# The high and low parts of x times y made from the residual by ScalarE and VectorE, without GpSimd's product

### What does this kernel compute?

```python
# x: (128, 128, 512), cond: (128, 512); 16 heads of 32
qkv = x @ c_attn_w + c_attn_b                       # causal attention with one more key and value
k = concat([cond @ uk_w.T + uk_b, k_word])          # from cond, 129 keys
v = concat([cond @ uv_w.T + uv_b, v_word])
attn = softmax(where(causal, q @ k.T / sqrt(32), -10000) + mask)
x = x + (attn @ v) @ c_proj_w + c_proj_b            # first residual
w = weight / sqrt(512) * cond[:, None, :]           # modulated 512x512 product per batch
w = w * rsqrt(sum(w * w, axis=2, keepdims=True) + 1e-8)
E = x.reshape(b, 512, 128)                          # the rows of x read as another shape
x = x + einsum('boi,bil->bol', w, E).reshape(b, 128, 512)
```

### Which lines change?

POOL no longer makes yx. ACT makes yx_hi chunk by chunk from xb with the scale as a per-partition operand, four instructions of 128x128 for each batch, and the first batch's stand ahead of the next keys' high part. DVE makes yx_lo by four fused instructions of 128x128 for each batch (xb times ysc minus yx_hi). DVE transposes the first batch's blocks before it inverts the second batch's sums. POOL normalizes the second batch in one go before it adds the bias. SP loads the x of the pair after next behind the second batch's placing.

```diff
@@ sync
-                for b in range(2):
-                    place_p(p, b)
-                    take_p(p, b)
+                place_p(p, 0)
+                take_p(p, 0)
+                place_p(p, 1)
                 if p.k + 2 < PAIRS:
                     sp.wait_ge(xb_done, p.count(1, 1))
                     load_x(p.at(2))
+                take_p(p, 1)
@@ gpsimd
-            def scale_y(q, b):
-                pool.wait_ge(x1_done, q.count(2, b + 1))
-                nc.gpsimd.tensor_tensor(
-                    yx[:, :, b, :], xb[:, q.slot, b].rearrange("p (c l) -> p c l", c=NC),
-                    ysc[:, q.batch() + b, :].unsqueeze(2).to_broadcast([P, NC, P]),
-                    ALU.mult).then_inc(yx_done, 1)
...
-                normalize(p, 0, range(NC))
+                normalize(p, 0)
+                normalize(p, 1)
                 add_bias(p)
-                if back:
-                    scale_y(p.at(-1), 0)
-                normalize(p, 1, range(0, 2))
-                if back:
-                    scale_y(p.at(-1), 1)
-                normalize(p, 1, range(2, NC))
@@ scalar
             def keep_yx_hi(q, b):
-                act.wait_ge(yx_done, q.count(2, b + 1))
-                nc.scalar.activation(yx_hi[:, :, b], yx[:, :, b], ACT.Copy).then_inc(yhi_done, 1)
+                act.wait_ge(x1_done, q.count(2, b + 1))
+                for c in range(NC):
+                    last = nc.scalar.activation(yx_hi[:, c, b], xb[:, q.slot, b, P * c:P * c + P], ACT.Copy,
+                                                scale=ysc[:, q.batch() + b, c:c + 1])
+                last.then_inc(yhi_done, 1)
...
+                if back:
+                    keep_yx_hi(p.at(-1), 0)
                 if ahead:
                     keep_k_hi(p.at(1))
                 if back:
-                    keep_yx_hi(p.at(-1), 0)
                     keep_yx_hi(p.at(-1), 1)
@@ vector
             def keep_yx_lo(q, b):
                 dve.wait_ge(yhi_done, q.count(2, b + 1))
-                splits_low(yx_lo[:, :, b], yx[:, :, b], yx_hi[:, :, b]).then_inc(ylo_done, 1)
+                for c in range(NC):
+                    last = nc.vector.scalar_tensor_tensor(
+                        out=yx_lo[:, c, b], in0=xb[:, q.slot, b, P * c:P * c + P],
+                        scalar=ysc[:, q.batch() + b, c:c + 1], in1=yx_hi[:, c, b].bitcast(F32),
+                        op0=ALU.mult, op1=ALU.subtract)
+                last.then_inc(ylo_done, 1)
...
+                transpose_blocks(p, 0)
                 invert_sum(p, 1)
-                transpose_blocks(p, 0)
```

More of the change, by code:

```diff
@@ L180, in build @@
         x1_done = sem("x1_done")
-        yx_done = sem("yx_done")
         yhi_done, ylo_done = sem("yhi_done"), sem("ylo_done")
@@ L306, in _, with normalize @@
             mask_out = pool.to_reg(MASK_OUT)
-            def scale_y(q, b):
-                pool.wait_ge(x1_done, q.count(2, b + 1))
-                nc.gpsimd.tensor_tensor(
-                    yx[:, :, b, :], xb[:, q.slot, b].rearrange("p (c l) -> p c l", c=NC),
-                    ysc[:, q.batch() + b, :].unsqueeze(2).to_broadcast([P, NC, P]),
-                    ALU.mult).then_inc(yx_done, 1)
-            def normalize(p, b, chunks):
+            def normalize(p, b):
                 pool.wait_ge(rz_done, p.count(2, b + 1))
-                for c in chunks:
+                for c in range(NC):
                     heads = slice(HC * c, HC * c + HC)
@@ L344, in step @@
                             .then_inc(sel_done, 1)
-                normalize(p, 0, range(NC))
+                normalize(p, 0)
+                normalize(p, 1)
                 add_bias(p)
-                if back:
-                    scale_y(p.at(-1), 0)
-                normalize(p, 1, range(0, 2))
-                if back:
-                    scale_y(p.at(-1), 1)
-                normalize(p, 1, range(2, NC))
             run_pairs(step)
-            scale_y(LAST, 0)
-            scale_y(LAST, 1)
         @block.scalar
```

### What did one profiled run look like?

One profiled execution on the slowest core, in us unless ns is written; L12 is line 12 of the kernel. 1 busy time (PEld: TensorE's weight loads), 2 busy tenths in 40 slices (PEclk: granted clock), 3 DMA queues, 4 the chain that ended last, 5 costly groups with the idle time before them and its releaser, 6 DMA issues.

```text
span 2548.0 us, 61813 instructions
## 1 busy us (share of the span) xinstructions
PE 2330.5 (91%) x23200; PEld 2049.3 (80%) x23200; DVE 1874.2 (74%) x6545; ACT 1555.6 (61%) x5668; POOL 1079.3 (42%) x969
## 2 busy tenths in 40 slices
PE   6799999999999999999999999999999999999995
PEld 6688888878888888888888888888888888888885
DVE  3677777787777777787777777777777777777774
ACT  4656756756756656656656656656656656657653
POOL 0334434444444444444444444344344344344342
PEclk8899999999999999999999999999999999999997
DMA  4355455454454454454454454454554554554553
GB/s 166 100 172 156 135 176 152 138 178 150 139 179 146 144 178 144 146 179 138 151 178 137 153 170 141 157 165 143 160 168 139 161 169 136 162 158 147 162 154 97
DMA packets 159516, 390.16 MB, mean 153 GB/s; under 512 B 16752, under 2 KB 33136, under 8 KB 142832
## 3 DMA queue, kind: packets, MB, share of 16 engines
q1 hardware_dynamic: 159216, 386.21, 49.1%
HBM read 218.11 MB, written 168.03 MB: 152 GB/s over the span
## 4 chain that ended last, share of the span: by engine, by line
ACT 41%; PE 36%; DVE 19%; issue 2%; DMA 1%; POOL 1%; SPq 0%; POOLq 0%; DVEq 0%; ACTq 0%
ACT S L389 31%; PE B L721 12%; PE att L751 8%; DVE pB L549 6%; PE A L677 5%; DVE yx_lo L490 5%; ACT aT_hi L476 5%; PE A L678 5%; PE A L679 5%; DVE k_lo L501 4%; ACT S L449 3%; ACT xT_hi L363 2%; DVE k_lo L504 2%; DVE xb L556 1%; POOL S L322 0%
## 5 line engine op out<-in xcount | busy, mean ns | idle before, releaser
L389 ACT ACTIVATE S<-S,nmax 128x129 f32<-128x129 f32 x2048 | 795.8, 413 | 1.0 <-DVE nmax L538 1.0
L322 POOL TENSOR_TENSOR S<-S,rz 128x512 f32<-128x512 f32 x512 | 520.3, 1043 | 537.5 <-DVE rz L542 537.5
L449 ACT ACTIVATE S<-att 128x1032 f32<-128x1032 f32 x256 | 266.1, 1039 | 748.5 <-PE att L751 748.5
L531 DVE CUSTOM_DVE_ANT_0 S<-S,maskb 128x129 f32<-128x129 f32 x2048 | 620.9, 368 | 138.0 <-POOL S L342 137.4
L342 POOL TENSOR_SCALAR_AFFINE_SELECT S<-S 128x1024 f32<-128x1024 f32 x256 | 284.1, 1110 | 892.7 <-ACT S L449 892.7
L389 ACT ACTIVATION_READ_ACCUMULATOR S<-S,nmax 128x1 f32 x2048 | 432.5, 211 | 0.0
L677 PE MATMUL A<-yx_hi,l_hi 128*128 128x256 f32 x1024 | 295.7, 289 | 111.8 <-DVE yx_lo L490 111.7
L677 PE MATMUL B<-xT_hi,w_hi 128*128 128x256 f32 x1024 | 295.6, 289 | 42.9 <-DVE xb L556 42.6
L677 PE MATMUL A<-xT_hi,w_hi 128*128 128x256 f32 x1024 | 295.9, 289 | 22.6 <-DVE w_lo L490 11.5
L677 PEld LDWEIGHTS A<-yx_hi,l_hi 128*128 128x128 f32 x1024 | 195.1, 191 | 123.6 <-issue 111.9
L549 DVE STREAM_TRANSPOSE pB<-S 128x2048 f32<-128x2048 f32 x128 | 291.4, 2277 | 1.1 <-POOL S L322 0.9
(11 more groups left out here) (102 smaller groups left out, 5706.7 us busy)
## 6 DMA issues: line engine op xcount, KB each, us to landing
p_blocks<-pB SPq DMA_DIRECT2D x512, 256.0 KB, 4.8
pT<-p_blocks SPq DMA_DIRECT2D x128, 1024.0 KB, 5.9
xin<-in_x SPq DMA_DIRECT2D x64, 512.0 KB, 3.6
vrow<-v_rows SPq DMA_DIRECT2D x64, 512.0 KB, 3.6
out<-xb SPq DMA_DIRECT2D x64, 512.0 KB, 6.8
maskb<-in_mask_Bx1x1xS_ff SPq DMA_DIRECT2D x64, 128.0 KB, 6.8
S<-in_L_cond_c_attn_w SPq DMA_DIRECT2D x2, 768.0 KB, 8.5
pB<-in_L_cond_uk_w SPq DMA_DIRECT2D x1, 1024.0 KB, 7.5
```

The costliest lines, as they stand in the source:

```text
L322: nc.gpsimd.tensor_tensor(s, s, rz[:, b, heads].unsqueeze(2).to_broadcast([P, HC, P]), ALU.mult).then_inc(norm_done, 1)
L389: last = nc.scalar.activation(S[b][:, h, :], S[b][:, h, :], ACT.Exp, bias=nmax[:, b, h:h + 1], accum_out=zsum[:, b, h:h + 1])
L449: nc.scalar.activation(S[n // 2][:, heads, :].rearrange("p (c j) k -> p j c k", c=2), scores[:, :, :, 0:KEYS], ACT.Copy, scale=QSCALE).the ...
L531: last = nc.vector.tensor_tensor_reduce(out=S[b][:, h, :], in0=S[b][:, h, :], in1=maskb[:, p.slot, b, :], scale=1.0, scalar=LOWEST, op0=AL ...
```

### How long did it take before?

| what | value |
|---|---|
| median of 3 runs | 2548.8 us (2548.78 to 2554.53) |
| the profiled execution | 2549.75 us, span 2548.0 us, granted clock 0.987 |
| busy: PE, DVE, ACT, POOL | 91%, 74%, 61%, 42% |
| chain that ended last, by engine | ACT 41%, PE 36%, DVE 19% |
| wait of PE's first modulated product for yx_lo | 111.7 us in 63 waits |
| wait of ACT's yx_hi for POOL's yx | 157.9 us in 66 waits |
| wait of PE's query projection for the first residual | 42.6 us in 58 waits |

### Did it help?

Change in run time: +7.1%.

The changed kernel takes 2732.49 us (2732.03 to 2733.27, 4 runs) against 2549.32 us of the kernel before on the same chip: ratio 1.0714, 95% interval 1.0695 to 1.0732, that is 183 us slower. The profiled execution's span is 2731.1 us, its mean granted TensorE clock 0.946 where it was 0.987.

A forecast was written before the change was run, and what follows sets the result against it. It took the writing of the last low part of y times x, held up by POOL's bias sum, as the bound: 1.4 us later times 62 pairs is 87 us, less about 5 in the last pair, giving 2631 us, range 2560 to 2690.

The forecast's parts named there:

- VectorE instructions with both tensors in SBUF wait for the whole POOL instruction under way: VectorE beside POOL: an SBUF-to-SBUF VectorE instruction waits for POOL's running one; the yx_lo pair takes 2.20 us, unhindered about 1.1.
- the arithmetic of it: Each pair: yx_lo waits for the bias sum until 1243.3, chunks add 2.0 us, product starts at 1245.45, 1.4 us later.
- it had VectorE arrive 0.3 us before the bias sum begins: VectorE at yx_lo: reached near 1240.6, with POOL's normalizations running to about 1240.9 and the bias sum to 1243.3.
- ScalarE's four chunks, taken at 1 us: ScalarE ahead of k's high part: chunks of 0.25 us delay that part by 1 us.
- take 0.25 us each, as was assumed: VectorE's eight yx_lo chunks behind the bias sum: 0.25 us each, 2.0 us together.
- The sum of 2631 us: Whole kernel: later product start over 62 pairs costs 87 us, the last pair gives back about 5; 2631 us predicted.
- The term of the loop: Loop over pairs: the modulated product starts 1.4 us later in each of 62 pairs, 87 us.
- the small term beside it, the last pair's 5 us: Last pair: without POOL's products it gives back about 5 us.
- The other side that was named: VectorE's yx_lo: chunked form does not wait for POOL, 1.2 us sooner per pair, about 2470 us; faster given 0.22.

### Why was the prediction right in direction and too small?

The main cause is the place of POOL's bias sum. With the changed kernel's order, VectorE's eight instructions for the low part of y times x come up just as that 2.35 us instruction starts, wait for all of it, and keep TensorE idle for about 4 us in each pair; in that stretch or up to 1.3 us behind it TensorE's clock falls in each of the 62 pairs from 2.4 to 1.2 GHz, and the modulated product runs part of its way at half speed. With only the bias sum moved back between the two normalizations, the kernel took 2498.8 us instead of 2732.5, and faster than the kernel before (2550.9 beside it).

- That VectorE instructions with both tensors in SBUF wait for the whole POOL instruction under way was right, and so was the arithmetic of it: 1.4 us per pair were forecast, and from the last exponential to the modulated product's start the chain of waits shows 9.25 us after (1320.87 to 1330.12) against 7.85 before (1236.18 to 1244.03), 1.40 us more. Two slips in the working changed nothing: it had VectorE arrive 0.3 us before the bias sum begins, where by its own rule the first instruction there passes with the last normalization (in the trace that was the 128x8 subtraction of k), and ScalarE's four chunks, taken at 1 us, last 1.18. Before, the two subtractions took 2.2 us together, with about 1.06 us of one normalization in their way; now eight chunks stand behind 2.35 us of bias sum and take 0.25 us each, as was assumed. The Trainium skill, "SBUF — State Buffer", section "Who interferes with whom", has this as a rule: a VectorE instruction with two SBUF inputs contends with a GpSimd instruction that reads SBUF, and the later one blocks until the other's end. The trace agrees: 4.33 us with the bias sum in the way, 2.18 without.
- The sum of 2631 us would have been the time had the clock held: with the idle stretch filled by matmuls that nobody reads, and yx_lo as late as in the changed kernel, the kernel took 2629.0 us. The term of the loop was right, 1.37 us per pair measured there (39.71 us against 38.34) and 1.4 forecast. That the small term beside it fits too is luck: 5 us were to come back in the last pair, and of the 5 that did come back in this run 1.4 lie behind the last pair's last copy of scores and 3.6 before the first product.
- The step that failed is the sum itself, which let each pair grow by the later start of the product alone (1.4 us, 87 us in all) and took the product's own length as unchanged. That length grew: from the product's start to the next copy of scores it was 6.8 us before and 8.1 to 9.6 us, 8.36 on average, in the changed kernel's 62 pairs. That is worth 2732.5 - 2629.0 = 103 us (about 95 of it in the loop), more than the wait that brings it about. The prediction treated TensorE's wait as time only, where it went from 1.66 to 4.05 us and so changed TensorE's speed afterwards. It also left out that the wait grows by more than the product's delay, 2.4 us against 1.4: the query projection ahead of it, which had waited 42.6 us in all for the first residual and now waits 0.6, ends about 1.0 us sooner.
- In the changed kernel itself, the last pair's 5 us did not come back: from the last pair's last copy of scores to the end it is 64.8 us now (2666.33 to 2731.1) and 63.0 before (2485.00 to 2548.0). It is a small term.
- The other side that was named, the chunked instructions not waiting for POOL, did not come about either. But with the bias sum alone moved back the changed kernel is in fact faster than the kernel before, by another way: the chain from the last exponential to the modulated product is 7.10 us there against 7.85. Up to the low part of k it takes 2.76 us instead of 3.02: the block transpose (2.25 us) and the first residual (0.57 us) are off it, ScalarE's chunks (1.18 us) and k's high part (1.55 us), which had run beside the transpose, are on it. The rest is the 128x8 subtraction of k, which takes 0.44 us of the chain instead of 0.93 with the wait behind it: in both kernels it ends with one of POOL's normalizations, and now comes up nearer to that end. 0.75 us times 62 pairs is 47 us; measured are 52.

What is not separated by a run of its own: how much of the gain of the version with the bias sum moved back comes from VectorE's order and how much from POOL's products being gone.

### What carries over to other kernels?

Where two engines exclude each other for whole instructions, ask of every reordering which long instruction now stands beside the critical one: the same bias sum was free in the 2.56 us in which POOL waited anyway and cost 234 us one place later. And when a change lengthens an idle stretch of TensorE, don't book the wait alone: look whether the granted clock behind the stretch is still 1.00, and price the work that follows at both levels. To tell the two apart, fill the stretch with matmuls that nobody reads.

### What did the runs show of the hardware?

- The clock's fall is not tied to the end of the idle stretch: in the changed kernel's 62 pairs it came between 2.2 us ahead of that end and 1.3 us behind it. After 4.05 us the product began at half speed in one pair, and after 3.99 us it ran 1.2 us at full speed in the next and fell only then. In the kernel before, whose idle stretches there are 1.7 us at most, the clock stayed at 1.00 in the loop. In the run with the bias sum moved back, where they are mostly 1.9 us, it fell behind two of them, of 1.90 and 1.89 us, and stayed at 1.00 behind others just as long. So that order, although it is the fastest here, loses about 1.5 us in a pair now and then.
- Between two POOL instructions one waiting VectorE instruction gets through: the 128x8 subtraction ends with the last normalization (1325.72 against 1325.69) and the next VectorE instruction then waits for the bias sum. With k's high part first it is the first chunk of yx_lo that passes so, and the other seven stand behind the bias sum.
- VectorE's four chunks of 128x128 cost about 1.0 us for one batch, against 0.69 us of the single 128x512 subtraction without POOL in its way (the last pair of the kernel before). The finer form costs engine time, and on the chain of waits too: with the bias sum moved back the eight chunks take 2.11 us of it, almost as much as the two single subtractions before (2.21 us) with 1.06 us of POOL in their way.
